# Key projections reordered before value projections at the start, and weight loads and signs reordered in the up stage

**Profile.** How to read it: one execution, slowest core, us unless ns; L and a number is a source line. 1 busy time by engine, 2 the same in 40 slices (tenths; PEclk the granted TensorE clock), 3 DMA queues, 4 the chain that set the end, 5 groups by cost and what they waited for, 6 DMA issues and landing times.

```text
span 2342.2 us, 32448 instructions; the slowest of 8 cores (2329.3 to 2342.2 us)
## 1 busy us (share of the span) xinstructions
PE 2288.9 (98%) x11136; PEld 1056.0 (45%) x11136; DVE 1216.7 (52%) x1779; ACT 875.1 (37%) x995; POOL 177.2 (8%) x326
## 2 busy tenths in 40 slices
PE   4999999999999999999999999999999999999998
PEld 1555544444444444444444444444444444444443
DVE  3788756654132445555533463636644444356266
ACT  2454436654322556666500010036655551000001
POOL 0000111110110111111100000010000000000000
PEclk7999999999999999999999999999999999999999
DMA  8799757776998899888553454777854425344435
GB/s 213 175 185 203 131 73 119 121 111 100 163 180 205 146 166 186 142 138 143 117 168 113 129 159 131 225 163 171 176 121 90 86 50 175 113 122 141 156 113 162
DMA packets 155870, 338.50 MB, mean 145 GB/s; under 512 B 15296, under 2 KB 72640, under 8 KB 145216
## 3 DMA queue, kind: packets, MB, share of 16 engines
q0 software_dynamic: 58368, 151.02, 40.8%
q1 hardware_dynamic: 95472, 177.25, 25.1%
q10 hardware_dynamic: 1872, 8.17, 1.1%
HBM read 383.56 MB, written 74.45 MB: 196 GB/s over the span
## 4 chain that ended last, share of the span: by engine, by line
PE 92%; DMA 5%; issue 1%; ACT 1%; DVE 1%; POOL 0%; DVEq 0%; ACTq 0%; POOLq 0%; SPq 0%
PE psc L581 32%; PE psc L451 28%; PE psc L437 9%; PE psc L541 9%; PE ps_k L411 5%; PE ps_v L421 5%; DMA ring<-up_pre 3%; DMA big<-wv_cm 1%; PE psc L597 1%; PE ps_tr L380 1%; PE psc L519 1%; PE psc L514 1%; DMA dS<-big 0%; DMA big<-x_own 0%; PE ps_kv L394 0%
## 5 line engine op out<-in xcount | busy, mean ns | idle before, releaser
L451 PE MATMUL psc<-big 128*128 128x512 bf16 x2560 | 566.3, 380 | 11.9 <-ACT big L1154 10.4
L581 PE MATMUL psc<-ring 128*128 128x512 fp8e4 x2432 | 526.2, 379 | 0.0
L451 PEld LDWEIGHTS psc<-big 128*128 128x128 bf16 x2560 | 250.2, 98 | 317.5 <-issue 19.1
L581 PEld LDWEIGHTS psc<-ring 128*128 128x128 bf16 x2432 | 237.9, 98 | 287.0
L1116 ACT ACTIVATE ring<-ring 128x2048 bf16<-128x2048 bf16 x128 | 238.8, 1908 | 37.1 <-DMA ring<-up_pre 37.1
L451 PE MATMUL psc<-big,ring 128*128 128x512 bf16 x1024 | 231.5, 379 | 0.0
L437 PE MATMUL psc<-big,ring 128*128 128x512 bf16 x1024 | 226.2, 379 | 0.0
L775 DVE TENSOR_TENSOR big<-ring 128x1024 bf16<-128x1024 bf16 x320 | 202.8, 686 | 44.0 <-PE psc L541 19.1
L581 PE MATMUL psc<-ring,big 128*128 128x512 fp8e4 x1024 | 222.3, 379 | 0.0
L1123 ACT ACTIVATE big<-big,os_bc 128x512 f32<-128x512 f32 x64 | 42.7, 716 | 441.9 <-DVE big L868 441.9
L451 PEld LDWEIGHTS psc<-big,ring 128*128 128x128 bf16 x1024 | 100.2, 98 | 120.8
(11 more groups left out here) (93 smaller groups left out, 1969.2 us busy)
## 6 DMA issues: line engine op xcount, KB each, us to landing
ring<-up_pre POOLq DMA_DIRECT2D x128, 512.0 KB, 10.4
ring<-dS SPq DMA_DIRECT2D x216, 256.0 KB, 3.1
big<-dn_pre POOLq DMA_DIRECT2D x20, 1024.0 KB, 11.1
big<-x_own SPq DMA_DIRECT2D x16, 1024.0 KB, 6.9
big<-x_oth SPq DMA_DIRECT2D x16, 1024.0 KB, 8.3
big<-x_own SPq DMA_DIRECT2D x64, 256.0 KB, 6.2
y<-big SPq DMA_DIRECT2D x64, 256.0 KB, 5.0
ring<-dn_pre POOLq DMA_DIRECT2D x12, 1024.0 KB, 12.0
```

The lines of the kernel that those rows point to most:

```text
L451: mm = e.matmul(bank[:, :], weights[:, w_col + dc * 128:w_col + (dc + 1) * 128], acts[:, start_col + dc * step:start_col + dc * step + 512 ...
L581: mm = e.matmul(banks[t][:, :], acts[:, kk, t * 128:(t + 1) * 128], dslot[dpos(K)][:, kk * 512:(kk + 1) * 512], start=(u == 0 and kk == 0) ...
```

**Old kernel.**

- time, median of 3: 2342.42 us
- profiled execution, its own time: 2343.77 us
- profiled execution, span of the slowest core: 2342.2 us (all cores: 2329.3 to 2342.2)
- TensorE busy: 2288.9 us, 98% of the span
- VectorE, ScalarE, GpSimd busy: 1216.7, 875.1, 177.2 us
- granted TensorE clock, 0 to 20, 20 to 40, 40 to 60, 60 to 80 us: 1.00, 0.58, 0.82, 1.00
- TensorE busy in the same stretches: 4.80, 6.66, 14.18, 20.00 us

**Reference program.**

```python
xn = _layernorm(x, axis=-1)
# attention
q = xn @ Wq.T + bq;  k = xn @ Wk.T + bk;  v = xn @ Wv.T + bv
sq = elu_plus_one(q);  sk = elu_plus_one(k)
kv = einsum('bhsd,bhse->bhde', sk, v)
attn = einsum('bhsd,bhde->bhse', sq, kv) / (einsum('bhsd,bhd->bhs', sq, sk.sum(2)) + EPS)
s = attn @ Wo.T
# feed-forward, weights by their signs
hidden = relu(einsum('bsd,hd->bsh', xn, sign(up_weight)) * up_scale)
out = einsum('bsh,dh->bsd', hidden, sign(down_weight)) * down_scale * output_scale
y = x + s * silu(out)
```

**Change tried.** At the start the keys of tile 1 and the transposes of tile 2 are put in front of the values of tile 0, and the keys of tile 2 in front of the values of tile 1; VectorE and ScalarE take their parts in the matching order, and the loads of tiles 1 to 3 wait for other quarters of the weights. In the up stage GpSimd asks for the weights of a pair ahead of a job's store and load. On ScalarE one sign of each pair stays between the copy and the first relu, and the other goes behind the second relu; the first pairs share their signs out accordingly.

```diff
@@ tensor_program
-            transposes(0)
-            for st in range(NSUB):
-                if 1 <= st < NSUB - 1:
-                    transposes(st + 1)
+            def keys(st):
                 xd = xn_dst(st)
                 e.wait_ge(fm_s, st + 1)
...
+                    if st == 0 and dc == 11:
+                        transposes(1)
                 mm.then_inc(kps_s, 1)
-                if st == 0:
-                    transposes(1)
+
+            def values(st):
+                xd = xn_dst(st)
                 if st >= 1:
                     e.wait_ge(vt_s, st)
...
                 mm.then_inc(vps_s, 1)
-                if st >= 1:
-                    kv_sum(st - 1)
+
+            transposes(0)
+            keys(0)
+            keys(1)
+            transposes(2)
+            values(0)
+            keys(2)
+            values(1)
+            kv_sum(0)
+            transposes(3)
+            values(2)
+            kv_sum(1)
+            keys(3)
+            transposes(4)
+            values(3)
+            kv_sum(2)
+            for st in range(4, NSUB):
+                if st + 1 < NSUB:
+                    transposes(st + 1)
+                keys(st)
+                values(st)
+                kv_sum(st - 1)
@@ vector_program (key_bias, key_map and value_bias are the bodies of the old loop)
+            ln_stats(0)
+            ln_shift(0)
+            to_features(0)
+            ln_stats(1)
+            ln_shift(1)
+            to_features(1)
+            key_bias(0)
+            ln_stats(2)
+            ln_shift(2)
+            key_map(0)
+            key_bias(1)
+            to_features(2)
+            key_map(1)
+            value_bias(0)
+            ln_stats(3)
+            key_bias(2)
+            ln_shift(3)
+            value_bias(1)
+            key_map(2)
+            to_features(3)
+            ln_stats(4)
+            ln_shift(4)
+            value_bias(2)
+            ln_stats(5)
+            ln_shift(5)
+            for st in range(3, NSUB):
...
@@ scalar_program, start
+            ln_rstd(0)
+            ln_apply(0)
+            ln_rstd(1)
+            ln_apply(1)
+            key_exp(0)
+            ln_rstd(2)
+            ln_apply(2)
+            key_exp(1)
+            ln_rstd(3)
+            key_exp(2)
+            ln_apply(3)
...
@@ up_act
                 e.copy(v1, bank_b[:, :]).then_inc(cp_s, 1)
-                if 1 <= n and n + 2 < NPAIR:
+                if n == 1:
+                    sign(c, 5)
+                elif 2 <= n and n + 2 < NPAIR:
                     sign(c, 2 * n + 4)
-                    sign(c, 2 * n + 5)
...
                 e.activation(h2[:, 0:512], bank_e[:, :], AF.Relu, scale=u2).then_inc(relu_s, 1)
+                if n == 1:
+                    sign(c, 6)
+                if 1 <= n and n + 2 < NPAIR:
+                    sign(c, 2 * n + 5)
...
                 if n == 0:
                     sign(c, 4)
-                    sign(c, 5)
@@ gpsimd_program
                 for n in range(NPAIR):
+                    if n + 4 < NPAIR:
+                        up_load(c, 2 * n + 8)
+                        up_load(c, 2 * n + 9)
                     if c == 0 and n - 3 in JOBS_AT_PAIR:
                         job_store(JUP + JOBS_AT_PAIR.index(n - 3))
                     if c == 0 and n in JOBS_AT_PAIR:
                         job_load(JUP + JOBS_AT_PAIR.index(n))
-                    if n + 4 < NPAIR:
-                        up_load(c, 2 * n + 8)
-                        up_load(c, 2 * n + 9)
@@ sync_program
             x_load(0)
+            x_load(1)
             e.wait_ge(wk_in[1], 16)
-            x_load(1)
-            e.wait_ge(wk_in[3], 16)
             x_load(2)
-            e.wait_ge(wv_in[1], 16)
+            e.wait_ge(wv_in[2], 16)
             x_load(3)
             e.wait_ge(wv_in[3], 16)
```

More of the change, by code:

```diff
@@ L674, in vector_program, with key_bias @@
             e.memset(ceps6[:], 1e-6).then_inc(ones_s, 1)
[L675 to L681, removed]
+            def key_bias(st):
                 p = st % 2
[L683 to L686, removed]
                 e.wait_ge(kps_s, st + 1)
@@ L694, in vector_program, with key_map, value_bias @@
                 e.tensor_scalar_min(ke[p], kb[p], 0.0).then_inc(kneg_s, 1)
+            def key_map(st):
+                p = st % 2
+                e.wait_ge(ke_s, st + 1)
+                if st >= 2:
+                    e.wait_ge(kv_s, st - 1)
+                e.scalar_tensor_tensor(sk_t[p], kb[p], 0.0, ke[p],
+                                       ALU.max, ALU.add).then_inc(sk_s, 1)
+            def value_bias(st):
+                p = st % 2
+                e.wait_ge(vps_s, st + 1)
+                e.tensor_tensor(v_t[p], ps_v[:, :], bv_bc, ALU.add).then_inc(vt_s, 1)
+            ln_stats(0)
[24 more added lines that the diff above has]
+            for st in range(3, NSUB):
+                if st + 1 < NSUB:
+                    to_features(st + 1)
+                if st + 3 < NSUB:
+                    ln_stats(st + 3)
+                key_bias(st)
                 if st + 3 < NSUB:
@@ L699, in vector_program @@
                         job_sum(JOBS_AT_TILE.index(st - ago), k)
[L700 to L706, removed]
+                key_map(st)
+                value_bias(st)
                 if st - 5 in JOBS_AT_TILE:
@@ L1072, in scalar_program, with key_exp @@
             e.activation(warm[:], ceps5[:], AF.Ln).then_inc(warm_s, 1)
-            for st in range(3):
+            def key_exp(st):
+                e.wait_ge(kneg_s, st + 1)
+                e.activation(ke[st % 2], ke[st % 2], AF.Exp).then_inc(ke_s, 1)
+            ln_rstd(0)
[9 more added lines that the diff above has]
+            ln_apply(3)
+            for st in (4, 5):
                 ln_rstd(st)
                 ln_apply(st)
-            for st in range(NSUB):
+            for st in range(3, NSUB):
                 if st + 3 < NSUB:
                     ln_rstd(st + 3)
-                e.wait_ge(kneg_s, st + 1)
-                e.activation(ke[st % 2], ke[st % 2], AF.Exp).then_inc(ke_s, 1)
+                key_exp(st)
                 if st + 3 < NSUB:
```

**After the run.** The kernel now needs 0.81% more time.

The changed kernel took 2361.48 us in the median (2358.75 to 2361.93) against 2342.93 us before: a ratio of 1.0081, interval 1.0067 to 1.0095, slower by 19 us where 14 us less were forecast. Times here leave out executions in which some cores ran at a lowered clock; on the chip of the first four experiments that leaves only 2342.75 and 2343.43 us of the kernel before (most others took 2367 to 2372 us, with pairs of cores at about 0.98), and those four are held against these two.

The account below looks back on a forecast made before the run. TensorE, busy for 98% of the span, was taken as the bound, so only its waits could shrink: 2342.4 - 6.5 (start) - 8 (up stage) = 2328 us, with 2321 to 2338 us in 8 of 10 cases.

Parts of the forecast that it names:

- the jobs' loads start a little later: Up stage, GpSimd's queue: job loads behind the up weights start later, covered by slack of about a pair; no cost.
- The strongest way to the other side: Second tile's load delays tile 0's keys, tile 3 late, late jobs hold ScalarE: both gains lost, 2347 us; no chance given.
- The start: Start of the kernel: keys and transposes run while value weights are on their way; 6.5 us gained, 8.1 at most.
- the late third tile: Start: tile 3 is asked for later; its statistics, shift and scaling may keep its transposes waiting up to 3 us.
- 8 us from loads in front and the moved sign together: Up stage: most of TensorE's 11.8 us of waits, 10.4 for the first relu and 1.4 for the copy, goes.
- The 37.1 us of the forecast: Up stage: ScalarE's signs, with the relus behind them, wait 37.1 us in all for up weights.

Follow-up runs that it names:

- the first four experiments: Changed kernel, jobs back in front: 2328.42 us; job's sign later: 2337.89, 2340.21. Kernel before, GpSimd's order alone: 2371.61, 2372.33; start alone: 2337.12.

**Why the prediction was wrong.**

The main cause of the measured outcome: with the up weights in front in GpSimd's queue, the down weights of a job (ten of these run beside the first half's up stage) land 3 to 6 us later behind the store that frees their buffer, ScalarE stands in its fixed order in front of their sign, and the copy behind that sign, which TensorE needs for a pair's fourth product, is late at each of the ten jobs. TensorE waited 28.1 us for that copy, and behind four of the waits it ran at a lowered clock for part of the next products, which took 7.7 us more. Put alone into the kernel before, this order made it slower by 29 us (2372 against 2343). With the old order put back, the changed kernel took 2328.4 us.

The step that failed was the sentence that the jobs' loads start a little later, which their slack of about a pair should cover; the sum put this cost at nothing. The slack was never read from a row. A pair takes 12.1 us. In the slowest core of the kernel before, the ten loads landed at most 5.3 us ahead of their signs: at two of them 0.6 and 0.7 us ahead, and at the second job 0.62 us too late. With the new order the signs waited 37.3 us in this stage in place of 0.6. The strongest way to the other side did name jobs that land late and hold ScalarE, but as the last part of a chain of three that was to give 2347 us in all, and so it carried too little weight; the late jobs alone cost more than that chain.

The start was right. Forecast were 6.5 us out of 8.1 at most, with up to 3 us lost to the late third tile. The trace shows 8.3 us at the values of tile 3, with a wait of 2.31 us for that tile's rows, and the new start alone made the kernel 6 us faster (2337.1 against 2343).

Of the up stage, the gain was right in size and put down to the wrong part, so that the sizes agree is in part luck. Forecast were 8 us from loads in front and the moved sign together. The moved sign alone brings 8.7 us (2337.1 to 2328.4 us, both with the new start and the queue's old order). Asking for the up weights earlier did lower ScalarE's wait for them: from 30.5 us, with the new start, the moved sign and the old order, to 19.6. Alone in the kernel before it also took away TensorE's long waits for the first relu (at most 0.6 us each, where one had taken 3.6). But the moved sign with the old order had already brought that wait to 0.4 us in all. So beside the moved sign this part of the change had almost nothing left to win, and it took time from loads that had little to spare. The 37.1 us of the forecast were also read too broadly: only about 10 of them fell into the first half's up stage, where the relus held TensorE, and 21 us came ahead of the second half's, where it did not wait.

That the order on ScalarE is the link, and not the traffic, is shown by moving only the job's sign behind the next pair's copy: all waits for the copy went, the time fell from about 2361 to 2339 us, and the four waits that stayed, 12.3 us, moved to the relu that now stood behind the sign. The Trainium skill states that ScalarE's queue is strictly first in, first out (TensorE: Matmul & The Clock Gate, section "Architectural detail: the array is 16× 32×32, not 1× 128×128"); the trace agrees, with the copy at 801.86 us right behind a sign that had waited 7.87 us.

Why the load was late was only half understood even after the first experiments. But for the first job of the stage, it has to wait for the store that frees its buffer, and both are transfers of the queue that brings the up weights. With the store alone put back in front, the kernel took about 2345 us, as before: at the second and third job the store landed in 6 instead of 12 us, but the load behind the up weights took 16 instead of 10.5. The Trainium skill states that transfers of all issuing engines run on the same 16 DMA engines and interleave (DMA: Bandwidth & Descriptors, section "Issuing engines are not separate DMA queues"); here store, load and up weights stand in one queue, so these traces, with 5 to 6 us added to the transfer just behind the up weights, cannot tell such sharing from the order within the queue, and no run tried it.

All in all the new start is worth about -6 us, the moved sign about -9 us, and the order of GpSimd's queue +34 us on top of these two (2362 against 2328 us, on different chips), or +29 us alone.

**What to carry to other kernels.**

Before a transfer is put ahead of another in a queue, read at each use of the other one when it lands and when its consumer is ready for it. A load whose consumer stands in an engine's fixed order ahead of critical work has only the slack of that consumer (here 0 to 5.3 us), however late its own result is needed. Where a wait blocks a critical instruction, moving the blocking instruction behind it in the engine's program brought 8.7 us here, and making its data arrive earlier took the time from another transfer. A load that reuses the buffer of a store has two transfers in a row on its path, and here either of them got longer when it stood just behind others.

**What the hardware showed that was not expected.**

A short wait of TensorE can cost a good part of itself again: behind the wait of 7.37 us the next 32 products took 9.58 us instead of 7.07, and behind one of 4.44 us 9.52, but behind one of 1.13 us they took 7.07. The length of the wait alone does not settle it: in a second trace of the changed kernel a wait of 2.11 us was followed by 8.75 us at a mean granted clock of 0.80, and one of 2.38 us by 7.07 us at 1.00.

With the old start, some cores stayed at a lowered clock long after it. In the kernel before with GpSimd's order alone changed, columns of which are the window, busy us and counts of PE, PEld, DVE, ACT and POOL, granted clock, DMA share and GB/s, core 4 and then core 0:

```profile
80.00:120.00 40.00, 40.00 (x228) 19.89 (x227) 27.02 (x46) 16.05 (x18) 0.53 (x1) 0.81 0.50 133
...
240.00:360.00 120.00, 120.00 (x761) 61.55 (x760) 83.61 (x143) 48.38 (x58) 11.39 (x21) 1.00 0.64 121
```

```profile
80.00:120.00 40.00, 39.74 (x267) 21.11 (x270) 33.37 (x59) 18.55 (x23) 0.53 (x1) 1.00 0.54 159
```

Core 4 ran at 0.81, which is neither of the two levels (1.2 and 2.4 GHz), from 60 to about 210 us and had 228 matmuls in the window in which core 0 had 267. It ended 46 us after core 0, part of which is its longer wait for the copy (27.8 against 16.8 us). The same may lie behind the 2370 us of the kernel before on that chip, by its clocks of 0.98 on pairs of cores, but no trace shows those executions. No execution with the new start on that chip showed pairs of cores at 0.98. Whether the start's order is the cause was not tried.
